# Attention and a mixture of experts in one kernel: four single slots at the end, and the stores of the normalised rows on GpSimd's queue

**Profiler page.** The page is one execution under the profiler, slowest core; times in us unless marked ns, Lnnn a source line. Parts: engine busy times, 40 slices in busy tenths (PEclk is TensorE's granted clock), DMA queues, the critical chain, the costliest instruction groups (busy, mean ns, idle before and its releaser), DMA issues.

```text
span 713.5 us, 15587 instructions
## 1 busy us (share of the span) xinstructions
PE 622.3 (87%) x5294; PEld 420.8 (59%) x5294; DVE 419.8 (59%) x909; ACT 354.9 (50%) x577; POOL 408.1 (57%) x333
## 2 busy tenths in 40 slices
PE   4687668899978988798799799999999999999991
PEld 2243233455545555454565477888778788877870
DVE  5857886667697546389966344445444444545440
ACT  3787457778769766265335333334233333433330
POOL 6579687969785012243306354675756656676543
PEclk9899885568786999899999999999999999999997
DMA  8500000224212979677606964865655655665533
GB/s 271 168 2 1 0 1 1 32 39 127 47 38 40 221 163 199 203 217 141 155 1 150 121 110 76 106 98 93 105 89 95 103 97 102 95 106 88 103 44 37
DMA packets 108044, 69.29 MB, mean 97 GB/s; under 512 B 78722, under 2 KB 101188, under 8 KB 107972
## 3 DMA queue, kind: packets, MB, share of 16 engines
q1 hardware_dynamic: 88916, 40.86, 26.0%
q0 software_dynamic: 19056, 27.43, 23.7%
HBM read 29.47 MB, written 22.15 MB: 72 GB/s over the span
## 4 chain that ended last, share of the span: by engine, by line
PE 51%; DVE 15%; POOL 10%; issue 10%; DMA 6%; ACT 5%; SPq 2%; POOLq 0%; DVEq 0%; ACTq 0%
PE bank L1442 49%; POOL arena L655 6%; DVE arena L1001 3%; DMA out<-w_stage,map_i 3%; POOL arena L648 2%; DMA qx<-qx 2%; SPq L498 2%; DVE hidden L1336 1%; PE bank L1793 1%; DVE arena L1111 1%; POOL arena L588 1%; DMA qx<-arena 1%; ACT arena L748 1%; DVE arena L966 1%; DVE bank L1342 1%
## 5 line engine op out<-in xcount | busy, mean ns | idle before, releaser
L1442 PE MATMUL bank<-arena 128*128 128x34 f16 (+6 forms) x1284 | 146.6, 260 | 27.2 <-DVE bank L1054 11.4
L1442 PE MATMUL bank<-qx,arena 128*128 128x256 f16 (+1 forms) x1584 | 158.5, 291 | 3.8 <-ACT hidden L808 2.6
L679 POOL DMA_INDIRECT out<-w_stage,map_i x71 | 113.6, 1600 | 68.7 <-DMA out<-w_stage,map_i 30.6
L1442 PEld LDWEIGHTS bank<-qx,arena 128*128 (+1 forms) x1584 | 126.9, 102 | 27.1 <-issue 11.5
L1442 PEld LDWEIGHTS bank<-arena 128*128 128x128 f16 (+2 forms) x1284 | 79.1, 108 | 80.0 <-issue 47.9
L666 POOL DMA_INDIRECT qx<-rows_d,map_i x71 | 74.6, 1051 | 82.6 <-DVE lane_w L1403 35.9
L1411 DVE TENSOR_TENSOR hidden<-bank,hidden 128x512 f32<-128x512 f32 x71 | 49.1, 691 | 115.9 <-ACT hidden L935 92.3
L935 ACT ACTIVATE hidden<-bank 128x512 f32<-128x512 f32 x71 | 42.4, 597 | 133.4 <-PE bank L1442 106.3
L1442 PE MATMUL bank<-arena,w_stage 128*128 x852 | 104.7, 273 | 1.5 <-ACT w_stage L941 1.2
L1442 PE MATMUL bank<-qx,w_sh 128*128 128x512 f16 x384 | 93.3, 390 | 9.1 <-DVE hidden L1336 7.5
L1442 PE MATMUL bank<-arena,qx 128*128 (+1 forms) x316 | 85.6, 395 | 16.9 <-DVE arena L1001 12.6
(11 more groups left out here) (186 smaller groups left out, 725.4 us busy)
## 6 DMA issues: line engine op xcount, KB each, us to landing
w_stage<-in_w_all SPq DMA_DIRECT2D x27, 512.0 KB, 4.8
out<-x_sb POOLq DMA_DIRECT2D x16, 512.0 KB, 8.0
x_sb<-in_x SPq DMA_DIRECT2D x8, 512.0 KB, 7.7
rows_d<-arena SPq DMA_DIRECT2D x8, 512.0 KB, 4.6
qx<-rows_d,map_i POOLq DMA_INDIRECT x71
qx<-qx SPq DMA_TRANSPOSE x71
out<-w_stage,map_i POOLq DMA_INDIRECT x71, 4.0
arena<-arena SPq DMA_TRANSPOSE x32, 2.5
```

Source lines behind the costliest of these rows:

```text
L679: pool.indirect_dma_start(out=out, out_offset=bass.IndirectOffsetOnAxis(ap=map_i[:, 1, i:i + 1], axis=0), in_=y_sb[:, r], in_offset=None, ...
L1442: return pe.matmul(o, a, b, start=first, stop=last, skip_group_check=not check)
```

**Starting point.**

| What | Value |
|---|---|
| Median time | 711.79 us |
| Profiled execution, its span | 715.23 us, 713.5 us |
| TensorE busy | 622.3 us (87% of the span) |
| TensorE busy between 400 and 678 us | 274.85 of 278 us |
| GpSimd scatters (L679) | 71, 113.6 us busy |
| GpSimd gathers (L666) | 71, 74.6 us busy |
| Issue of a store of rows (L504) on SyncE's queue | 8, from 0.58 to 1.72 us |
| Its time to landing, median | 4.6 us |

**Computes.**

```python
x = x + attention(layernorm(x), ctx)        # x (4, 1024, 256), 64 keys per batch, 16 heads
y = layernorm(x)                            # the "normalised rows", 4096 of 256
shared = (silu(y @ sh_gate.T) * (y @ sh_up.T)) @ sh_down.T
w, idx = top_k(softmax(y @ gate_w.T), 2)    # 8 experts, 2 per token, w normalised
routed = sum over the 2 picks of w * expert_idx(y)   # same form, hidden 512
out = x + shared + routed
```

**Patch.** Where the single slots stand, and which queue stores the rows.

Slot 0 is single in both kernels. Before, the 25 big slots are spread over slots 1 to 44 and slot 45 is single. Now they are spread over slots 1 to 41, and slots 42 to 45 are single. Slots 36, 39, 42, 43, 44 and 45 are the last singles now, and 35, 38, 40, 42 and 45 were before. All eight stores of rows move from SyncE to GpSimd: three after the first two `store_x`, four in the pass q = 5 and one in the pass q = 7 of the loop over weights.

```diff
-        big = [0 < n < NSL - 1 and n * NBIG // (NSL - 2) > (n - 1) * NBIG // (NSL - 2) for n in range(NSL)]
+        LAST = 4
+        MIX = NSL - 1 - LAST
+        big = [0 < n <= MIX and n * NBIG // MIX > (n - 1) * NBIG // MIX for n in range(NSL)]
...
-            store_x2(0)
-            store_x2(1)
             for g in range(2, NG):
                 transpose_x2(g)
-                store_x2(g)
                 if g >= 5 and g < NG - 1:
                     load_w(g + 2)
...
+            def store_x2(g):
+                pool.wait_ge(x2l_ready, g + 1)
+                pool.dma_start(rows_t[:, bass.ts(g, GT), 0:C],
+                               x2_hl[g % XB].rearrange("p t a c -> p t (a c)").bitcast(F32)).then_inc(x2_stored[g % XB], 16)
+
             for g in range(2):
                 store_x(g)
+            for g in range(3):
+                store_x2(g)
...
                 if q // 2 + 1 < NG:
                     store_x(q // 2 + 1)
+                if q == 5:
+                    for g in range(3, NG - 1):
+                        store_x2(g)
+                if q == 7:
+                    store_x2(NG - 1)
```

More of the change, by code:

```diff
@@ L691, in store_x @@
                                x_sb[:, g * GT:(g + 1) * GT, :]).then_inc(x_stored[g], 16)
+            rows_t = rows_d.rearrange("(t p) c -> p t c", p=P)
+            def store_x2(g):
+                pool.wait_ge(x2l_ready, g + 1)
+                pool.dma_start(rows_t[:, bass.ts(g, GT), 0:C],
+                               x2_hl[g % XB].rearrange("p t a c -> p t (a c)").bitcast(F32)).then_inc(x2_stored[g % XB], 16)
             for g in range(2):
                 store_x(g)
+            for g in range(3):
+                store_x2(g)
             AHEAD = 3
```

**Outcome.** The edit cost 2.4% of the run time.

The kernel became slower: 729.87 us (median of ten runs, 721.0 to 736.5) against 712.24 us (ten runs, 706.08 to 721.27), a ratio of 1.0242 with a 95% interval of 1.0189 to 1.0295. That is slower by over 1%, the way that was forecast, but above the forecast range of 710 to 727 us. The ratios given are those on record, from fast runs alone, and differ by up to 0.6% from the ratios of the medians beside them. The profiled execution took 728.82 us (span 727.1, against 713.5).

What follows compares the result with a forecast made beforehand. The prediction took the tail's chain of waits through scatters to set the end, losing 8.5 to 10 us, with 2 to 3 us back in the middle: net about 7 us slower, 719 us, range 710 to 727.

Steps and rivals of the forecast that it cites:

- the tail: At the end, gathers of slots 44 and 45 wait on two single-slot buffers and hold scatters 39 and 40: 8.5 to 10 us lost.
- the sum of the tail: From slot 42's lane weights near 682 us, GpSimd's gathers and scatters take 40 us, to 722 against 713.5.
- 2 to 3 us back: In the middle, SyncE's transposes no longer stand behind stores, so TensorE's 5.79 us wait shrinks by 2 to 3 us.
- the stores cost nothing on GpSimd: In the middle, GpSimd issues the moved stores while it would idle; no loss was counted.
- The strongest way to the other side: Whole 5.79 us wait goes, slot 39's scatter is not held, shorter rounds save 3 us more: 703 us; faster by over 1%, 0.09.

**Why the direction was right and the size was not.**

**The main cause, the tail: right in mechanism, and in size as far as the traces show it.** The prediction held that single slots have two buffers, so that with four of them in a row the gathers of slots 44 and 45 wait until the lane weights (the routing weights gathered with the rows) of slots 42 and 43 are formed, and hold the scatters of slots 39 and 40 that stand behind them in GpSimd's queue. It counted 40 us from there to the end and 8.5 to 10 us lost. In the changed kernel GpSimd stood idle for 9.96 us ahead of that gather, 39.9 us passed from the gather to the end, and the stretch from the first gather to the end grew by 9.7 us. This figure is good to a few us: in the four kernels with the new order the part from the first gather to slot 42's first matmuls, which the wait does not touch, took 297.6 to 302.1 us. With the order of the slots alone the kernel took 1.0172 times as long as before; with four buffers for single slots added, which removes the wait and nothing else in the order, 1.0042. So the main cause of the measured loss is the two buffers' wait under four singles in a row.

**What the sum of the tail left out.** The same wait also delivers the rows of slot 44 late: TensorE stood for 5.35 us, and then worked slower. The prediction did not have this, and in the changed kernel it stayed hidden, since the scatters were later still. From slot 42's first matmuls to the end it took 46.7 us with the new order alone, 42.0 with the scatters put ahead of the gathers at the end, and 37.4 with four buffers. So 4.7 of these 9.3 us came back with the scatters set free, and the rest did not, because the late rows then set the end.

**The step that failed: "2 to 3 us back" in the middle.** The prediction reasoned that SyncE's transposes of the rows would go out sooner without stores between them, that TensorE's wait of 5.79 us for the last of the eight groups, group 7, would shrink by 2 to 3 us, and that the stores cost nothing on GpSimd. Instead 2.1 us were lost up to the first gather, and the wait was 6.47 us. All times in the next two paragraphs are counted from TensorE's transposes of group 0.

The gain was mis-sized. With only the last five stores moved SyncE issued the transposes of group 7 at 51.9 us, against 52.1 to 52.3 in the four kernels with all stores on SyncE, so 0.2 to 0.4 us sooner.

A cost was put at nothing, as the prediction looked only at the transposes behind the stores and not at those ahead of them. SyncE had issued the first three stores behind its last transposes of the attention output, at 8.9, 10.5 and 19.7 us; GpSimd issued them at 7.2, 7.9 and 8.8. The slowest attention transpose took 6.8 to 8.1 us to land in the five kernels where SyncE issued these stores, and 10.6 and 10.7 us in the two with all stores moved. In the changed kernel TensorE waited 4.0 us for it, and its next twelve matmuls took 2.74 us instead of 1.47. SyncE began the transposes of group 3 at 27.6 us instead of 24.4, and those of group 7 at 54.4 instead of 52.2: 3.2 us lost, of which about 1 was regained. With only the first three stores moved TensorE's wait was 5.3 us, and with only the other five it was 1.6, close to the 1.4 of before.

The Trainium skill, "DMA: Bandwidth & Descriptors", section "Issuing engines are not separate DMA queues", says that transfers issued by different engines run on the same 16 DMA engines and interleave, and that spreading them saves only the time to issue. The trace agrees: SyncE was spared issues of 0.6 to 1.7 us, and the last attention transpose, issued within 2 us of GpSimd's first store, took 10.7 us to land instead of 8.1. Whether it was the stores themselves or also group 2's transposes, which SyncE now issues right behind the attention transposes (at 8.8 us instead of 12.1), was not taken apart.

**The total.** The tail's 9.7 us plus 2.1 us in place of minus 2 to 3 makes about 12 us, 724 us from 711.8. The median showed 17.6 us, with an interval of the ratio from 1.0189, that is 13.5 us at the least. So the failed step does not account for the whole difference. The profiled executions differ by 13.6 us, of which 1.75 lie ahead of anything that was changed; the one before was 3 us above its median and the changed one 1 us below, and what made the other 4 us in the medians is in no trace. The size of the stores' part stays open too: with all stores moved alone four runs gave 1.0181 (1.0105 to 1.0256) and medians of 1.0126, while its halves gave 1.0026 and 0.9986; the whole change took 6.0 us more in medians than the new order alone (729.87 against 723.85), and the traces show 2.1 to 3.3 us with all stores moved.

**The strongest way to the other side was no way.** It said that the whole wait for group 7 would go, which stayed at 6.47 us, and that with slot 39's scatter not held the shorter rounds of single slots would save 3 us. With the new order and four buffers for single slots it was not held, and no gain came (715.62 us against 712.92). A single's round is shorter, 4.6 us against 6.5, but it moves one tile where a big slot's moves two. The last eight tiles took 32.9 us as two big and four single slots, and 30.3 as three big and two single ones.

**What to carry to other kernels.**

When the order of work is changed, count for each kind of work how many buffers the new order needs in a row, and look at what stands behind the first waiting instruction in the same queue. Such a wait is not a loss by itself: the kernel before had eleven gathers that waited for lane weights, the longest for 8.1 us, while TensorE was busy for 274.85 of the 278 us up to the tail. The one of 9.96 us held the scatters on which the end depended. In a tail of rounds that wait for each other, compare rounds per unit of work, not per round. Before a transfer is moved to another queue, ask which transfer it used to stand behind, and who waits for that one.

**What the runs showed of the hardware that was not expected.**

After the wait of 5.35 us in the tail of the changed kernel TensorE's next twelve matmuls took 4.56 us, where those of a single slot's first product took 2.76 in the kernel before. The windows of the changed kernel (busy time and number by engine, then granted clock, DMA share, GB/s) show the clock, which went from 1.00 of full speed to 0.74 in the stretch with the wait and 0.60 in the one behind it, so half speed (1.2 of 2.4 GHz) for most of that one, and back:

```profile
684.00:688.40 4.40, 4.40 (x31) 2.80 (x30) 2.02 (x5) 1.28 (x3) 1.02 (x1) 1.00 0.00 2
688.40:694.40 6.00, 0.69 (x11) 0.51 (x8) 2.09 (x6) 1.53 (x2) 3.21 (x3) 0.74 0.49 71
694.40:699.00 4.60, 4.56 (x14) 1.86 (x15) 0.00 (x0) 0.00 (x0) 2.51 (x2) 0.60 0.74 102
699.00:705.00 6.00, 6.00 (x53) 4.25 (x50) 3.15 (x7) 2.72 (x4) 3.11 (x2) 1.00 0.33 36
```

So the late rows cost TensorE 5.35 us of standing and 1.8 us of slower work behind it. With the new order alone the clock was 0.50 over the third of these stretches, and the twelve matmuls took 5.30 us. With the new order and four buffers the clock stayed at 1.00 over the first three of these stretches.
